# Eight-core attention and expert layer: probabilities as the stationary operand of the value products

## What was changed

The value product A is turned. Before, values were stationary and probabilities moved (up to 512 columns), with further matmuls of ones for the denominators. Now each 128x128 block of probabilities is stationary and 65 columns move: the 64 values of one head and a column of ones, so the denominator comes as a 65th output column. Values are stored 130 wide for a head pair. The result has queries on partitions: VectorE takes the reciprocal of the sums and multiplies, four TensorE transposes turn it back, VectorE copies it out. ScalarE's Ln and Exp for the reciprocal are gone. The rate of keys is now the per-partition scale of the exponential; key tables are not multiplied by it, so the matmuls that spread the rates go from four of a tile to one, for the queries alone (`qtb`). In the opening, weights load in halves of 512 columns, interleaved with the x tiles, each half with its own semaphore. `reckon` has new costs, models loads, and keeps the two halves of a key or query projection together; attnb has 10 slots for 9.

```diff
+    opening = [("WL", 0, 0), ("XL", 0), ("WL", 0, 1), ("XL", 1), ("WL", 2, 0), ("WL", 1, 0), ("XL", 2), ("XL", 3),
+               ("WL", 1, 1), ("WL", 2, 1), ("LL",), ("WO",)]
+    for n, x in enumerate(opening):
+        put(x, "POOL", 6000 if x[0] == "LL" else 1100, *([(opening[n - 1], 0)] if n else []))
+        if x[0] in ("WL", "WO"):
+            put(("load", *x), "DMA", 5600 if x[0] == "WL" else 11200, (x, 1000))
...
-            put(("A", u), "PE", 100 + 1.25 * n, *after)
+            put(("A", u), "PE", 4 * (n // 128) * 42, *after)
...
+    v_scr = nc.dram_tensor("v_scr", [NPAIR, 128, T // 128, 130], BF16).ap()
...
+    vseg = sb("vseg", [128, NKV, 8, 130], BF16)
...
+    vsb = sb("vsb", [128, 2, 4, 4, 130], BF16)
...
+    qtb = sb("qtb", [128, 2, 4, 128], BF16)
+    rec = sb("rec", [128, 2, 8], F32)
+    attm = sb("attm", [128, 2, 4, 128], BF16)
...
+            g.memset(vsb[:, :, :, :, :], 1.0)
...
-                        dst, src = ((wk_sb, wk), (wv_sb, wv), (wq_sb, wq))[x[1]]
-                        g.dma_start(out=dst[:, :, :].rearrange("p c n -> p (c n)"), in_=src[:, :]).then_inc(S[f"ld_w{x[1]}"], 16)
+                        w, hf = x[1:]
+                        dst, src = ((wk_sb, wk), (wv_sb, wv), (wq_sb, wq))[w]
+                        g.dma_start(out=dst[:, :, 512 * hf:512 * (hf + 1)],
+                                    in_=src[:, :].rearrange("p (c n) -> p c n", c=NCH)[:, :, 512 * hf:512 * (hf + 1)]).then_inc(S[f"ld_w{w}{hf}"], 16)
...
-                    for tb in range(4):
-                        m = pe.matmul(fbank(x)[:, 128 * tb:128 * (tb + 1)],
-                                      rate[:, a % NXB, tb:tb + 1].broadcast_to([128, 128]), ident_f)
-                    m.then_inc(S["p_rb"], 1)
...
-                            pe.matmul(pA[64 * hd:64 * (hd + 1), 0, cols(u)], vseg[:, s % NKV, (kb + h) % 8, 64 * hd:64 * (hd + 1)],
-                                      prob[:, slot, h, hd, cols(u)], start=kb + h == 0, stop=False, tile_position=(0, 64 * hd),
-                                      skip_group_check=True)
+                            for qb in range(first_col(u) // 128, 4):
+                                m = pe.matmul(pA[:, qb // 2, 130 * (qb % 2) + 65 * hd:130 * (qb % 2) + 65 * (hd + 1)],
+                                              prob[:, slot, h, hd, 128 * qb:128 * (qb + 1)], vseg[:, s % NKV, (kb + h) % 8, 65 * hd:65 * (hd + 1)],
+                                              start=kb + h == 0 and hd == 0 and qb % 2 == 0, stop=False, skip_group_check=True)
                     if last:
                         for hd in range(2):
-                            pe.matmul(pA[64 * hd:64 * (hd + 1), 0, :], lv_sb[:, p, 64 * hd:64 * (hd + 1)], plat[:, (2 * i + p // 4) % 2, hd, :],
-                                      start=False, stop=True, tile_position=(0, 64 * hd), skip_group_check=True)
-                    for hd in range(2):
-                        for h in (0, 1):
-                            r = 2 * hd + h
-                            m = pe.matmul(pA[32 * r:32 * (r + 1), 1, cols(u)], ones_b[:, 0:32], prob[:, slot, h, hd, cols(u)],
-                                          start=kb == 0, stop=False, tile_position=(0, 32 * r), skip_group_check=True)
-                    if last:
-                        for hd in range(2):
-                            m = pe.matmul(pA[64 * hd:64 * hd + 32, 1, :], lat1[:, 32 * (p % 4):32 * (p % 4) + 32], plat[:, (2 * i + p // 4) % 2, hd, :],
-                                          start=False, stop=True, tile_position=(0, 64 * hd), skip_group_check=True)
+                            for qb in range(4):
+                                m = pe.matmul(pA[:, qb // 2, 130 * (qb % 2) + 65 * hd:130 * (qb % 2) + 65 * (hd + 1)],
+                                              plat[:, (2 * i + p // 4) % 2, hd, 128 * qb:128 * (qb + 1)], lv_sb[:, p, hd, :],
+                                              start=False, stop=True, skip_group_check=True)
                     m.then_inc(S["p_a"], 1)
                 elif kind == "N":
                     P = x[1]
                     pe.wait_ge(S["d_acc"], nth["AC", P])
-                    pe.matmul(fbank(x), sel_b, denb[:, P % 2, :]).then_inc(S["p_n"], 1)
+                    for qb in range(4):
+                        m = pe.transpose(fbank(x).bitcast(BF16)[:, 128 * qb:128 * (qb + 1)], attm[:, P % 2, qb, :], ident_b)
+                    m.then_inc(S["p_n"], 1)
                 elif kind in ("OP", "OP+"):
                     b, hf = x[1:]
...
+                        scale = SCALE
                     else:
                         if KEYN[u] >= NPB:
                             a.wait_ge(S["p_a"], nth["A", KEYU[KEYN[u] - NPB]])
                         out = prob[:, KEYN[u] % NPB, h, :, cols(u)]
-                    a.activation(out, pS[h][:, :, cols(u)], AF.Exp, scale=SCALE).then_inc(S["a_exp"], 1)
-                elif kind == "NR":
-                    P = x[1]
-                    a.wait_ge(S["p_n"], nth["N", P])
-                    if P >= 2:
-                        a.wait_ge(S["d_nrm"], nth["NM", P - 2])
-                    a.activation(inv[:, P % 2, :], fbank(("N", P)), AF.Ln).then_inc(S["a_x"], 1)
-                    steps += 1
-                    a.wait_ge(S["a_x"], steps)
-                    a.activation(inv[:, P % 2, :], inv[:, P % 2, :], AF.Exp, scale=-1.0).then_inc(S["a_inv"], 1)
+                        t = (kb + h) // 4
+                        if p == 0 and (kb + h) % 4 == 0:
+                            a.wait_ge(S["a_rate"], nth["RS", t])
+                        scale = rate[:, t, (kb + h) % 4:(kb + h) % 4 + 1]
+                    a.activation(out, pS[h][:, :, cols(u)], AF.Exp, scale=scale).then_inc(S["a_exp"], 1)
                 elif kind == "R2":
                     b = x[1]
                     a.wait_ge(S["d_st2"], nth["XN", b])
...
-                    part = ctb[:, t % NXB, :, :]
-                    v.tensor_tensor(part, part, fbank(("RB", t)).unsqueeze(1).broadcast_to([128, 2, TT]), ALU.mult).then_inc(S["d_tab"], 1)
+                    if t >= NXB:
+                        v.wait_ge(S["d_q"], nth["QE", t // 4 - 1, 3, 1])
+                    v.scalar_tensor_tensor(qtb[:, :, t % 4, :], fbank(("RB", t))[:, 0:128].unsqueeze(1).broadcast_to([128, 2, 128]), SCALE,
+                                           ctb[:, t % NXB, :, 0:128], ALU.mult, ALU.mult).then_inc(S["d_tab"], 1)
...
-                    v.tensor_copy(denb[:, P % 2, :], pA[:, 1, :])
-                    v.tensor_copy(avf[:, P % 2, :], pA[:, 0, :]).then_inc(S["d_acc"], 1)
+                    sums = pA[:, :, 0:260].rearrange("p b (n c) -> p b n c", c=65)
+                    v.reciprocal(rec[:, P % 2, :].rearrange("p (b n) -> p b n", b=2), sums[:, :, :, 64]).then_inc(S["d_x"], 1)
+                    done += 1
+                    v.wait_ge(S["d_x"], done)
+                    v.tensor_tensor(attm[:, P % 2, :, :].rearrange("p (b q) (h c) -> p b (q h) c", b=2, c=64), sums[:, :, :, 0:64],
+                                    rec[:, P % 2, :].rearrange("p (b n) -> p b n", b=2).unsqueeze(3).broadcast_to([128, 2, 4, 64]),
...
-                    v.wait_ge(S["a_inv"], nth["NR", P])
-                    v.wait_ge(S["d_acc"], nth["AC", P])
+                    v.wait_ge(S["p_n"], nth["N", P])
...
-                    v.tensor_tensor(attnb[:, P % NAT, :], avf[:, P % 2, :], inv[:, P % 2, :], ALU.mult).then_inc(S["d_nrm"], 1)
+                    v.tensor_copy(attnb[:, P % NAT, :], fbank(("N", P)).bitcast(BF16)[:, 0:TT]).then_inc(S["d_nrm"], 1)
```

More of the change, by code:

```diff
@@ L38 @@
 NQS = 5
-NAT = 9
+NAT = 10
 NWR = 8
@@ L97, in reckon @@
     land = 3000
+    opening = [("WL", 0, 0), ("XL", 0), ("WL", 0, 1), ("XL", 1), ("WL", 2, 0), ("WL", 1, 0), ("XL", 2), ("XL", 3),
[4 more added lines that the diff above has]
+            put(("load", *x), "DMA", 5600 if x[0] == "WL" else 11200, (x, 1000))
     for a in range(NXT):
         out = [(("KP+", a - NXB, 3, 1), 0), (("VP+", a - NXB, 3, 1), 0), (("QP+", (a - NXB) // 4, 3, 1), 0)] if a >= NXB else []
-        put(("XL", a), "POOL", 1100, *out)
+        if a >= NXB:
+            put(("XL", a), "POOL", 1100, *out)
+        put(("load", "XL", a), "DMA", 5600, (("XL", a), 1000))
         for b in range(4):
@@ L104, in reckon @@
             put(("XS", m), "SP", 60, *([(("ST", m - 2), 100)] if m >= 2 else []))
[L105 to L112, removed]
+            put(("load", "XS", m), "DMA", 1500, (("XS", m), 500))
+            put(("ST", m), "DVE", 1500, (("load", "XS", m), 2000))
+        put(("CL", a), "SP", 120, *([(("KE", a - NXB, 3, 1), 100), (("RBE", a - NXB), 100)] if a >= NXB else []))
+        put(("RS", a), "ACT", 600, (("ST", 4 * a + 3), 150))
     fill("LK", (), 300, ("LKE",), "DVE", 200, (("LL",), land))
@@ L117, in reckon @@
         for w in (0, 2, 1):
-            fill("CM", (w, hf), 1750, ("CE", w, hf), "DVE", 4400, (("WL", w), 14000 + 9000 * (0, 2, 1)[w]))
```

(80 more changed lines are left out.)

7 lines of the change are left out of this document (1 added, 6 removed), and 2 rows, old and new, of the table SEMS.

## What the kernel has to compute

```python
q, k, v = (heads(layernorm(x) @ W) for W in (Wq, Wk, Wv)); q, k = rope(q), rope(k)
k_full, v_full = concat(k, lat_k @ W_lk), concat(v, lat_v @ W_lv)
mask = s < page_end(t)            # pages of 16 tokens; the latents are always visible
attn = softmax(where(mask, q @ k_full.T / 8, -inf))
x = x + merge(attn @ v_full) @ W_out
g = layernorm(x); top2 of g @ Wg, softmax of the two -> weights
x = x + sum_e weights[e] * ((silu(g @ W1[e]) * (g @ W2[e])) @ W3[e])
```

## The kernel as it stood

| | |
|---|---|
| time, median of 3 runs | 2799.88 us (2776.4 to 3012.18) |
| the profiled execution | 2769.06 us, span 2767.2 us |
| busy: TensorE / its weight loads | 2300.0 / 1287.1 us |
| busy: ScalarE / VectorE / GpSimd | 1579.3 / 1169.6 / 356.7 us |
| exponentials of the scores, ScalarE | x1280, 1062.1 us busy |
| mean granted TensorE clock, slowest core | 0.943 |

### One profiled run, no edit

The page is one execution under the profiler, slowest core; times in us unless marked ns, Lnnn a source line. Parts: engine busy times, 40 slices in busy tenths (PEclk is TensorE's granted clock), DMA queues, the critical chain, the costliest instruction groups (busy, mean ns, idle before and its releaser), DMA issues. The chain is left out here.

```text
span 2767.2 us, 58583 instructions; the slowest of 8 cores (2719.4 to 2767.2 us)
## 1 busy us (share of the span) xinstructions
PE 2300.0 (83%) x24500; PEld 1287.1 (47%) x24508; DVE 1169.6 (42%) x2036; ACT 1579.3 (57%) x2006; POOL 356.7 (13%) x518
## 2 busy tenths in 40 slices
PE   0279959899699898899999888883989999999980
PEld 0133323333233323333322222222989999999980
DVE  0566645545334523434433101125644554446435
ACT  0013526277476386678767999970545555555540
POOL 1012010201100301001010100004121111111105
PEclk9889979999899999899999999995999999999995
DMA  9564673455633335433332623314788888888879
GB/s 175 138 190 120 187 152 100 130 128 147 131 93 118 101 88 114 108 92 93 106 132 81 141 77 72 82 33 139 124 156 143 144 150 146 139 146 141 138 224 302
DMA packets 145348, 361.25 MB, mean 131 GB/s; under 512 B 32448, under 2 KB 41024, under 8 KB 142528
## 3 DMA queue, kind: packets, MB, share of 16 engines
q0 software_dynamic: 66320, 189.31, 35.3%
q1 hardware_dynamic: 78768, 168.20, 21.5%
HBM read 412.01 MB, written 71.30 MB: 175 GB/s over the span
## 5 line engine op out<-in xcount | busy, mean ns | idle before, releaser
L1070 ACT ACTIVATE prob<-ps 128x1024 bf16<-128x1024 f32 (+3 forms) x1280 | 1062.1, 901 | 285.2 <-PE ps L875 269.2
L1386 DVE TENSOR_TENSOR hid<-hid,ps 128x1024 bf16<-128x1024 bf16 x256 | 312.6, 1221 | 319.3 <-ACT hid L1101 319.3
L875 PE MATMUL ps<-qsl,kseg 64*128 64x512 bf16 (+3 forms) x2560 | 388.5, 355 | 66.0 <-ACT prob L1070 46.8
L1101 ACT ACTIVATE hid<-ps 128x1024 bf16<-128x1024 f32 x256 | 262.2, 1024 | 274.1 <-PE ps L1000 274.1
L894 PE MATMUL ps<-prob,vseg 128*64 128x512 bf16 (+3 forms) x2560 | 360.9, 362 | 43.1 <-DVE prob L1198 43.1
L1198 DVE TENSOR_TENSOR prob<-prob,mask_sb 128x256 bf16<-128x256 bf16 x512 | 139.8, 287 | 407.7 <-ACT prob L1070 403.2
L994 PE MATMUL ps<-xtm,ring 128*128 128x0 bf16 x4096 | 275.1, 221 | 23.0 <-DVE xtm L1368 12.8
L1000 PE MATMUL ps<-xtm,ring 128*128 128x0 bf16 x4096 | 274.4, 221 | 0.0
L822 PE MATMUL ps<-xb,wk_sb 128*128 128x512 bf16 x1024 | 260.4, 391 | 16.6 <-DVE rot_sb L1182 11.8
L848 PE MATMUL ps<-wv_sb,xb 128*128 128x512 bf16 x1024 | 260.6, 386 | 5.9 <-ACT vsb L1056 2.2
L994 PEld LDWEIGHTS ps<-xtm,ring 128*128 128x128 bf16 x4096 | 243.6, 99 | 24.3 <-DVE xtm L1368 13.2
(11 more groups left out here) (156 smaller groups left out, 1584.1 us busy)
## 6 DMA issues: line engine op xcount, KB each, us to landing
ring<-wuvy POOLq DMA_DIRECT2D x192, 512.0 KB, 5.9
kseg<-k_scr SPq DMA_DIRECT2D x160, 256.0 KB, 3.3
vseg<-v_scr SPq DMA_DIRECT2D x160, 256.0 KB, 4.4
xs<-xr SPq DMA_DIRECT2D x64, 512.0 KB, 4.7
xb<-xt POOLq DMA_DIRECT2D x16, 1024.0 KB, 21.6
k_scr<-rot_sb POOLq DMA_DIRECT2D x128, 128.0 KB
v_scr<-vsb POOLq DMA_DIRECT2D x32, 512.0 KB, 4.5
x<-xr SPq DMA_DIRECT2D x16, 512.0 KB, 3.9
```

Of the source, the lines that this page charges most:

```text
L875: m = pe.matmul(pS[h][:, hd, cols(u)], kseg[64 * hd:64 * (hd + 1), s % NKV, k0:k0 + 128], qsl[64 * hd:64 * (hd + 1), P % NQS, cols(u)])
L1070: a.activation(out, pS[h][:, :, cols(u)], AF.Exp, scale=SCALE).then_inc(S["a_exp"], 1)
L1101: a.activation(hid[:, c, h, :, :], ps[2 * (v % 2)][:, :, :], AF.Silu).then_inc(S["a_si"], 1)
L1386: v.tensor_tensor(part, part, ps[2 * (u % 2) + 1][:, :, :], ALU.mult).then_inc(S["d_h"], 1)
```

## Measured

Run time went down by 3.3%.

The kernel after took 2673.32 us (median of 4 runs, 2670.16 to 2679.51), the one before 2788.14 us in the same comparison. The ratio is 0.9673 (95% interval 0.9641 to 0.9704): faster by 3.3%, about 91 us of 2770, where 285 had been forecast. The ratio leaves out executions in the chip's slower state, such as one of the kernel before at 3012.18 us, and without them the kernel before takes about 2770 us.

The account below looks back on a forecast made before the run. TensorE was taken to bound the attention's middle, ScalarE only its end. Savings of 170 + 20 + 70 + about 25 us made 285 us off 2770, giving 2485 us, range 2390 to 2610.

Parts of the forecast that it names:

- the exponential with a scale from memory I take as equal: Attention on ScalarE: reading the exponential's scale from memory instead of a constant was taken to add no time.
- 70 us for the opening: Kernel start: with half weights first and no rates for keys, key projections start at 40 to 50 us; 70 us gained.
- the turned product: Attention on TensorE: 8960 matmuls of 65 columns at 50 ns, 448 us, replace 361 + 237 us; about 150 us less.
- the 190 forecast: TensorE's saving: some 170 us from value products, denominators and latents' old matmuls, plus about 20 us from rate-spreading matmuls.
- The slow case: Turned product: short matmuls pace at 90 ns, costing 806 us, 185 more than before; about 2860 us; chance of slower 0.02.
- all this work is on the path: Attention: the savings count in the time, since TensorE is filled with projections until ScalarE takes over.
- the 25 that were counted for ScalarE and less waiting: Attention: ScalarE loses Ln and Exp of 32 normalisations, roughly 40 us; about 25 counted, together with less waiting.
- ScalarE's floor: Attention: ScalarE's least time, about 1110 us after some 120, was said to lie under the attention's new end.

## Review

### Why the prediction was wrong, and where it was right

The forecast was 2485 us, 285 us less than 2770; measured were 2673 us, a ratio of 0.967 for a forecast of 0.897. The direction was right and the size was not. The gain of 91 us comes, as far as is known, from the turned value product, which took TensorE 404 us in place of 622, and from the smaller work taken off with it; no run put that part back alone. Of the 194 us that are missing, some 60 to 70 went to the exponential's scale, which is the largest part that a run could give back. 70 were counted for an opening that brought nothing. The rest is less exactly known. Two steps of the forecast failed, and a third was counted too high.

**The step that failed first: "the exponential with a scale from memory I take as equal".** It is not equal. The median exponential of the scores took 1019 ns with a constant scale and 1107 ns with the column of rates, and all 1280 of them held ScalarE for 1164 us instead of 1062. This is the main cause that the change brought 3.3% and not more. With a constant 1.0 put in its place, which leaves the keys' rates out of the scores, and nothing else changed, the ratio fell from 0.967 to 0.942, some 60 to 70 us; with a constant 0.125 read from memory, the old kernel became 1.6% slower. The Trainium skill, "ScalarE: Activation LUTs", section "What ACT_TABLE_LOAD costs", says that each such per-partition operand adds about 93 ns to an activation. The trace agrees, with 88 ns in the median.

**That loss came in two ways.** ScalarE had become the limit: from 1400 to 1690 us it was busy 283 of 290 us, where it had been 248 with TensorE at 258. There the longer exponential counts in full: two of them came round every 2.01 us, and every 1.84 us with the constant scale. And the program fixes the order of every engine's work beforehand, for exponentials of 902 ns. With that one number raised by 100 ns, which changed only the order of the instructions and left the exponentials as long as before, the ratio went from 0.967 to 0.951. So an order computed anew gave back 1.6 of the 2.5 points; the remaining 0.9 points, some 25 us, separate that kernel from the one with a constant scale. Only this one value was tried, so it is likely, and not shown, that the order helps because it fits the true length.

**The step that failed second: 70 us for the opening, which was to start the key projections early by loading halves of the weights first.** The first key projection did start early, at 37 us instead of 144.5 us, even before the 40 to 50 us of the forecast. But the work behind it did not move: the first exponential started at 235 us, against 205 us before. With the old order of loads put back (the halves stayed, and so did the keys without rates) that projection started at 106 us and the first exponential at 225 us, and the ratio was 0.962 against 0.967: the new order of the loads was worth nothing. First TensorE waited 55 us for small loads issued behind the large ones. When these were moved to the front, the time stayed (ratio 0.965), because the stores of the first projected keys stand behind the same large loads, and the rotation buffers, two of them, were not free until 111 us. The Trainium skill, "DMA: Bandwidth & Descriptors", section "Two DMAs through the same engine are not ordered", says that descriptors within one queue of one DMA engine start in order. The trace agrees with that: GpSimd issued the last large load at 16.0 us, which landed at about 107.5, and the slowest store of a rotated tile, issued some 30 us after that load, landed at about 107 too, 61.6 us after its issue, where the median store took 4.6 us. Loads that SyncE issued in the same first 100 us took 10.4 us in the median; that the stores would be as quick from another engine was not tried. An early start bought nothing while the loads took the first 100 us of the queues (DMA share 1.01). And the 37.4 us that TensorE had waited for key tables multiplied by rates came back as 47.5 us of waiting for queries read from DRAM, where that had been 6.0 us.

**What was right: the turned product.** The forecast took 50 ns for a matmul of 65 columns behind a new 128x128 stationary block; it took 45 ns, 390 us for 8704. With the latents, TensorE's value products went from 622 to 404 us, and the matmuls that spread the rates from 26.7 to 7.5 us: 237 us less, more than the 190 forecast. The slow case that the forecast named, 90 ns each, did not come. TensorE's busy time as a whole fell by only 154 us, from 2300 to 2147, since the unchanged score products rose from 389 to 435 us; with the constant scale they stood at 415 us and the whole fell by 190 us, to 2110. That this is the forecast's 190 is partly chance, as it comes of a larger saving and a rise that the forecast did not have. Why the score products rose was not tested.

**What was overrated: "all this work is on the path".** Even with the constant scale the gain was 160 us of the 285. TensorE's busy time fell by its 190 us there, so 30 of them did not reach the time, nor did the opening's 70 or the 25 that were counted for ScalarE and less waiting. From 1400 us on that kernel too had ScalarE busy 286 of 290 us and TensorE 220, so TensorE's saving turned into waiting there. The forecast took ScalarE's floor to lie under the new end, and left out that ScalarE does not run without pause until it takes over: in the kernel after it waited 169 us before exponentials of the keys and 91 us before those of the latents. That this makes up all of the missing 55 us was not tested by itself.

```profile
1400.00:1690.00 290.00, 219.76 (x3192) 123.59 (x3190) 31.68 (x101) 286.27 (x339) 0.00 (x0) 0.99 0.26 78
```

This is the window of the kernel with the constant scale; the columns are length, busy time and count of TensorE, its weight loads, VectorE, ScalarE and GpSimd, then granted clock, DMA share and GB/s.

### What to carry to other kernels

Where a change unloads one engine, price what it adds to the next one as strictly: here a scale moved from a constant to a column cost each of 1280 exponentials 88 ns, and it counts most once the other engine has stopped being the limit. An order fixed from assumed durations should be computed again when a duration changes; one number was worth 1.6% here. Judge an opening by when the first piece of the bottleneck's work starts, not by when the first matmul does, and count stores as queued behind the loads that the same engine issued before them, as the trace shows them here.

### What was not expected of the hardware

- A matmul of 65 moving columns with its own 128x128 stationary block went at 45 ns, close to the 44 ns of one with 8 columns, and well below the 65 ns of one with 128.
- Between 1400 and 1690 us the granted clock was 0.86 in the kernel after and 0.99 in the kernel with a constant scale, although TensorE was busy for the same 220 us in both. Over all cores it was 0.86 to 0.91 and 0.96 to 0.99. In shorter slices it reads 1.00 in most and 0.50 in some, as from 1414 to 1416 us, so TensorE was at times at the lower of its two levels, 1.2 and 2.4 GHz. TensorE waited 0.52 us in each unit with the longer exponentials and 0.43 us with the shorter. The old value products with the scale from memory kept 0.98 to 1.00, with TensorE busy for 249 to 255 us and waiting 0.41 us in each unit. So the clock was low only where the longer exponentials and the shorter value products stood together; what in TensorE's work decides it was not tested. Score products of 512 columns had a mean of 429 ns against 393 ns between 1450 and 1600 us, but ScalarE set the pace there.
